# Score stage of a four-layer graph network on one core: a fourth pipeline stage and a new order of ScalarE's work

## The chip, the cores and the metric

The kernel runs on one core of one Trainium2 chip. The metric is the device time of one launch in microseconds (us). The time of the kernel before is the median of three runs; one more execution was taken with the hardware profiler, and every row below is from that one.

## What is computed

The input `x` is 128 graphs of 128 nodes with 128 channels. Four layers follow each other, each with layernorm and relu in front and `x` added behind: a normalised graph convolution, an attention over 256 edges, a spectral filter with the eigenvectors of a Laplacian, and two graph convolutions followed by short LSTMs. The change lies in the first half of the attention layer. Cut to what matters there:

```
h  = relu(layernorm(x))
Xq = h @ W_lin.T ; Xv = h @ W_val.T               # 4 heads of 32 channels
e  = sum_d leaky_relu(Xq[src] + Xq[dst], 0.2) * a  # one score per graph, edge and head
```

## The kernel before

The program is a row of blocks that all engines enter together: matrices of the graph, the order of the edges, the eigenvectors (here the first layer is computed beside them), `scores`, `softmax`, `layers` and `lstms`. `scores` (line 1185) makes the scores of the attention and stores them in a scratch buffer in HBM; `softmax` (line 1324) loads all of them back in one transfer (line 1333) and so starts after the last one is stored.

In `scores` the 128 graphs are 16 pairs k of two lanes l, and a lane is four graphs, 512 columns. The steps of a pair, with the semaphores named as in the code:

- `y` (VectorE, line 1210): batch norm of the first layer's output, into `y[l]`.
- `yT` (TensorE, line 1283): four transposes into `first[l][:, 0, :]`.
- `statistics` (VectorE, line 1216 and lines 316 to 323): `x` is summed and its row statistics taken; ends with `var`.
- `root` (ScalarE, line 1246): square root; `scale` (VectorE, lines 170 to 173, 1181 and 1182): refines it into the layernorm's factor and offset.
- `h` (ScalarE, line 1173, in `normalise`): four relus for each lane, with scale and offset as operands.
- `hT` (TensorE, line 1291): four transposes of `h[l]`; ScalarE copies them to SBUF (line 1256, semaphore `hTk`).
- `qv` (TensorE, line 1296): both projections of the lane; ScalarE evicts one half (lines 1260 and 1261, `qa`) and VectorE the other (lines 1227 and 1228, `qd`).
- `z` (TensorE, line 1303): the sum of source and target for 256 edges, by a product with 0/1 columns; ScalarE evicts it (line 1265, `zk`) and VectorE makes the leaky relu of it in place (line 1233, `leak`).
- `s` (TensorE, line 1309): the scores of four heads; ScalarE evicts them (line 1271, `sk`), and SyncE stores them (line 1319, `stored`).

`piped` (line 90) sets the order: in turn t an engine does its list of steps, a step of stage s for pair t - s. The first turns and the last ones are written out, and those between are a hardware loop. Every engine works through its list strictly in order and waits on semaphores. The PSUM tiles are `first[l]` and `second[l]`, two banks each. In the kernel before, `second[l]` takes the transposes of `h` in its second bank, and after that `qv`, `z` and `s` in turn, so that the transposes of pair k wait until the scores of pair k - 1 have been copied out.

Of the kernel before, what the change touches and what calls it, by code (L numbers as in the profile page):

```python
# [16 lines left out]
ACT = mybir.ActivationFunctionType  # L17
AX = mybir.AxisListType

P = 128  # L20
# [6 lines left out]
PAIR = 2  # L27
# [23 lines left out]
class Link:  # L51
# [7 lines left out]
    def mark(self, ins):  # L59
        ins.then_inc(self.sem, 1)  # L60
        self.n += 1
# [1123 lines left out]
def scores(nc, T, N, B, lane, sb, sem, scratch):  # L1185
# [14 lines left out]
    with nc.Block() as block:  # L1200
        @block.vector
        def _(v):
            link = Link(v, step)
            batchnorm_affine(nc, v, link, T["st2"], T["bn2"], T["L0_g2"], T["L0_be2"], T["L0_b2"], 1, bn_var, bn_sd, tmp, -1.0)

            def run(k, name):
                if name == "y":

                    for l in range(PAIR):
                        nc.vector.tensor_scalar(y[l][:, :], big[:, bass.ds(of_pair(k, l), CH)], T["bn2"][:, 0, 0:1], T["bn2"][:, 1, 0:1],  # L1210
                                                ALU.mult, ALU.add).then_inc(S["y"], 1)
                if name == "statistics":
                    for l in range(PAIR):
                        v.wait_ge(S["yT"], mark(k, l))
                        xs = x[:, bass.ds(of_pair(k, l), CH)]
                        link.mark(nc.vector.tensor_tensor(xs, xs, first[l][:, 0, :], ALU.add))
                    link.sync()
                    v.sem_inc(T["passed_v"], 1)
                    norm_statistics(nc, link, N, x, k).then_inc(S["var"], 1)
                if name == "scale":  # L1220
                    v.wait_ge(S["sd"], k + 1)
                    norm_scale(nc, link, N).then_inc(S["scale"], 1)
                for l in range(PAIR):
                    if name == "qv":
                        v.wait_ge(S["qv"], mark(k, l))
                        qv = second[l][:, 1, :].rearrange("p (b w d) -> p b w d", b=2, w=2)
                        link.mark(nc.vector.tensor_copy(xq[l][:, 2 * P:4 * P].rearrange("p (b d) -> p b d", b=2), qv[:, :, 0, :]))
                        nc.vector.tensor_copy(big[:, bass.ds(of_pair(k, l) + 2 * P, 2 * P)].rearrange("p (b d) -> p b d", b=2),
                                              qv[:, :, 1, :]).then_inc(S["qd"], 1)
                    if name == "z":  # L1230

                        v.wait_ge(S["zk"], mark(k, l))
                        nc.vector.scalar_tensor_tensor(zl[l][:, :], second[l][:, :, :].rearrange("p k c -> p (k c)"), LEAK, zl[l][:, :],
                                                       ALU.mult, ALU.max).then_inc(S["leak"], 1)

            piped(v, 3, [(1, "statistics"), (2, "qv"), (1, "scale"), (0, "y"), (2, "z")], run, link, PAIR + NORM_STATISTICS + NORM_SCALE + PAIR)

        @block.scalar
        def _(a):
            a.wait_ge(bn_var, 1)  # L1240
            nc.scalar.activation(tmp["sd"][:, 0:1], tmp["q"][:, 0:1], ACT.Sqrt).then_inc(bn_sd, 1)

            def run(k, name):
                if name == "root":
                    a.wait_ge(S["var"], k + 1)
                    nc.scalar.activation(N["sd"][:, :], N["q"][:, :], ACT.Sqrt).then_inc(S["sd"], 1)
                if name == "h":

                    a.wait_ge(S["scale"], k + 1)
                    a.sem_inc(T["passed_a"], 1)  # L1250
                    for l in range(PAIR):
                        normalise(nc, N, x, h, k, l).then_inc(S["h"], 1)
                for l in range(PAIR):
                    if name == "hT":
                        a.wait_ge(S["hT"], mark(k, l))
                        nc.scalar.activation(hT[l][:, :], second[l][:, 1, :], ACT.Copy).then_inc(S["hTk"], 1)
                    if name == "qv":
                        a.wait_ge(S["qv"], mark(k, l))
                        qv = second[l][:, 0, :].rearrange("p (b w d) -> p b w d", b=2, w=2)
                        nc.scalar.activation(xq[l][:, 0:2 * P].rearrange("p (b d) -> p b d", b=2), qv[:, :, 0, :], ACT.Copy)  # L1260
                        nc.scalar.activation(big[:, bass.ds(of_pair(k, l), 2 * P)].rearrange("p (b d) -> p b d", b=2), qv[:, :, 1, :],
                                             ACT.Copy).then_inc(S["qa"], 1)
                    if name == "z":
                        a.wait_ge(S["z"], mark(k, l))
                        nc.scalar.activation(zl[l][:, :], second[l][:, :, :].rearrange("p k c -> p (k c)"), ACT.Copy).then_inc(S["zk"], 1)
                    if name == "s":
                        if l == 0:

                            a.wait_ge(S["stored"], k * (16 * PAIR))
                        a.wait_ge(S["s"], mark(k, l))  # L1270
                        nc.scalar.activation(sc[l][:, :], second[l][0:HEADS, :, :].rearrange("p k c -> p (k c)"), ACT.Copy).then_inc(S["sk"], 1)

            piped(a, 3, [(2, "hT"), (2, "qv"), (1, "root"), (2, "z"), (1, "h"), (2, "s")], run)

        @block.tensor
        def _(p):
            def run(k, name):
                for l in range(PAIR):
                    if name == "yT":

                        p.wait_ge(S["y"], mark(k, l))
                        for b in range(GB):
                            last = nc.tensor.transpose(first[l][:, 0, b * P:(b + 1) * P], y[l][:, b * P:(b + 1) * P], ident)
                        last.then_inc(S["yT"], 1)
                    if name == "hT":
                        if not (isinstance(k, int) and k == 0):

                            p.wait_ge(S["sk"], mark(k - 1, l))
                        p.wait_ge(S["h"], mark(k, l))
                        for b in range(GB):  # L1290
                            last = nc.tensor.transpose(second[l][:, 1, b * P:(b + 1) * P], h[l][:, b * P:(b + 1) * P], ident)
                        last.then_inc(S["hT"], 1)
                    if name == "qv":
                        p.wait_ge(S["hTk"], mark(k, l))
                        for b in range(GB):
                            last = nc.tensor.matmul(second[l][:, b // 2, (b % 2) * 2 * P:(b % 2 + 1) * 2 * P], hT[l][:, b * P:(b + 1) * P],
                                                    T["Wqv"][:, :], start=True, stop=True)
                        last.then_inc(S["qv"], 1)
                    if name == "z":
                        p.wait_ge(S["qa"], mark(k, l))  # L1300
                        p.wait_ge(S["qd"], mark(k, l))
                        for b in range(GB):
                            last = nc.tensor.matmul(second[l][:, b // 2, (b % 2) * E:(b % 2 + 1) * E], xq[l][:, b * P:(b + 1) * P], T["GT"][:, :],
                                                    start=True, stop=True)
                        last.then_inc(S["z"], 1)
                    if name == "s":
                        p.wait_ge(S["leak"], mark(k, l))
                        for j in range(2):
                            last = nc.tensor.matmul(second[l][0:HEADS, j, :], T["ahead"][:, :], zl[l][:, j * CH:(j + 1) * CH], start=True, stop=True)
                        last.then_inc(S["s"], 1)  # L1310

            piped(p, 3, [(1, "yT"), (2, "hT"), (2, "qv"), (2, "z"), (2, "s")], run)

        @block.sync
        def _(sp):
            with sp.Fori(0, PAIRS) as k:
                for l in range(PAIR):
                    sp.wait_ge(S["sk"], mark(k, l))
                    sp.dma_start(scratch[bass.ds(k * (PAIR * GB) + l * GB, GB), :, :].rearrange("b h e -> h b e"),
                                 sc[l][:, :].rearrange("h (b e) -> h b e", b=GB)).then_inc(S["stored"], 16)  # L1320
            sp.wait_ge(S["stored"], 16 * PAIR * PAIRS)
# [699 lines left out]
```

## Time and profile before

| | us |
|---|---|
| median of 3 runs | 2188.66 (2187.71 to 2190.32) |
| profiled execution, its own time | 2188.8 |
| its span, first to last instruction | 2187.1 |
| VectorE's first `y` in `scores` starts | 862.54 |
| the load of the scores in `softmax` is issued | 1096.38 |

| engine | busy in the span |
|---|---|
| TensorE matmuls | 1827.2 us (84%) |
| VectorE | 1671.1 us (76%) |
| ScalarE | 1213.1 us (55%) |

In the profile PE is TensorE's matmuls, PEld its weight loads, DVE is VectorE, ACT is ScalarE and SP is SyncE. A float32 matmul shows as two instructions. A row of the timeline merges equal instructions: start, length from the first start to the last end, engine, line, and count. The length of a row contains the tail of the last instruction, so the step from one start to the next is shorter than the row.

### The profile page before, as it was taken

How to read it: one execution, taken by the hardware profiler on the slowest of the kernel's cores; microseconds unless marked ns; L12 is line 12 of the kernel's file. 1: busy time of each engine (PE TensorE's matmuls, PEld its weight loads, DVE VectorE, ACT ScalarE, POOL GpSimd, SP SyncE). 2: the span in 40 equal slices, each digit the busy share in tenths (PEclk: the TensorE clock that was granted, in tenths of full speed). 3: DMA queues.
4: the chain of work that ended last, by engine and by line, in shares of the span. 5: the costliest groups of instructions: out<-in, count | busy, mean ns of one | idle time of the engine just before them, and what ended most of it. 6: DMA issues, size and time to landing. Idle time of an engine off the chain costs nothing. (4 is left out here: it accounts for less than half of the span.)

```text
span 2187.1 us, 35340 instructions
## 1 busy us (share of the span) xinstructions
PE 1827.2 (84%) x9135; PEld 1433.0 (66%) x9135; DVE 1671.1 (76%) x6963; ACT 1213.1 (55%) x2947; POOL 116.9 (5%) x335
## 2 busy tenths in 40 slices
PE   3689888988867781999928999997599999998898
PEld 2577666766623331555526888886488888888788
DVE  5899999999998888677565666664677777777776
ACT  1255555555446671666604666665466666666664
POOL 0001111111000000000011112110000000000000
PEclk7555555555579995999958999999799999999998
DMA  4200000000000000000000000000101100110100
GB/s 114 62 1 0 0 0 0 0 0 0 1 1 1 1 1 0 2 2 2 3 10 10 29 19 27 20 19 30 76 1 39 39 11 30 39 39 1 39 20 20
DMA packets 29401, 38.97 MB, mean 18 GB/s; under 512 B 2749, under 2 KB 21886, under 8 KB 28030
## 3 DMA queue, kind: packets, MB, share of 16 engines
q1 hardware_dynamic: 29310, 37.88, 5.2%
q8 instruction: 42, 0.69, 0.1%
q14 instruction: 49, 0.40, 0.1%
HBM read 20.57 MB, written 17.30 MB: 17 GB/s over the span
## 5 line engine op out<-in xcount | busy, mean ns | idle before, releaser
L1733 ACT ACTIVATE ls_g<-ls_gates,ls_lbias 128x256 f32<-128x256 f32 (+2 forms) x624 | 304.8, 564 | 109.6 <-PE ls_gates L1695 56.2
L1662 PE MATMUL ls_gates<-ls_Xhi,ls_Wih_hi 128*128 128x256 f32 (+2 forms) x624 | 214.7, 356 | 65.0 <-DVE ls_Xhi L1832 45.8
L1662 PE MATMUL ls_gates<-ls_Xhi,ls_Wih_lo 128*128 128x256 f32 (+2 forms) x624 | 210.4, 350 | 0.0
L1662 PEld LDWEIGHTS ls_gates<-ls_Xhi,ls_Wih_hi 128*128 128x128 f32 x624 | 127.9, 205 | 78.8 <-DVE ls_Xhi L1832 50.2
L642 ACT ACTIVATE eig_mu<-eig_pS,tiny 128x1 f32<-128x1 f32 x126 | 33.1, 263 | 243.3 <-PE eig_pS L709 239.1
L1484 ACT ACTIVATE g_lane<-g_B 128x512 f32<-128x512 f32 x128 | 76.4, 597 | 122.9 <-PE g_B L1558 68.5
L1662 PE MATMUL ls_gates<-ls_Xlo,ls_Wih_hi 128*128 128x256 f32 (+2 forms) x624 | 142.9, 347 | 0.7 <-DVE ls_Xlo L1837 0.4
L1779 ACT ACTIVATE ls_g<-ls_c 128x512 f32<-128x512 f32 (+2 forms) x144 | 70.2, 487 | 116.0 <-DVEq L1818 116.0
L716 PE MATMUL eig_pP<-IAQ,eig_u 128*128 128x128 f32 x252 | 95.9, 482 | 46.0 <-DVE eig_u L493 44.1
L1662 PEld LDWEIGHTS ls_gates<-ls_Xhi,ls_Wih_lo 128*128 128x128 f32 x624 | 127.7, 205 | 8.7
L716 PEld LDWEIGHTS eig_pP<-IAQ,eig_u 128*128 128x128 f32 x252 | 60.2, 297 | 102.7 <-DVE eig_u L493 102.7
L709 PEld LDWEIGHTS eig_pS<-eig_c,ones 128*128 128x128 f32 x252 | 60.4, 298 | 93.2 <-DVE eig_c L425 81.4
L681 PE MATMUL eig_pD<-big,L_W 128*128 (+1 forms) x246 | 121.4, 594 | 0.0
L1662 PEld LDWEIGHTS ls_gates<-ls_Xlo,ls_Wih_hi 128*128 128x128 f32 x624 | 107.5, 200 | 14.4 <-DVE ls_Xlo L1837 3.3
L1692 PE MATMUL ls_gates<-ls_Yhi,ls_Whh_hi 128*128 128x256 f32 (+2 forms) x384 | 112.7, 312 | 0.0
L1692 PE MATMUL ls_gates<-ls_Yhi,ls_Whh_lo 128*128 128x256 f32 (+2 forms) x384 | 112.5, 312 | 0.0
L709 PE MATMUL eig_pS<-eig_c,ones 128*128 128x3 f32 x252 | 71.3, 353 | 43.6 <-DVE eig_c L425 32.3
L1173 ACT ACTIVATE g_lane<-x,g_ln_ba,g_ln_ra 128x128 f32 (+1 forms) x256 | 102.5, 480 | 7.2 <-DVE g_ln_ba L1182 7.2
L711 PE MATMUL eig_pX<-IAQ,eig_xm 128*128 128x128 f32 x252 | 93.9, 474 | 0.0
L720 PE MATMUL eig_pQ<-IAQ,eig_u 128*128 128x128 f32 x252 | 93.9, 474 | 0.0
L1832 DVE TENSOR_TENSOR ls_Yhi<-ls_g 128x256 fp32r<-128x256 f32 (+2 forms) x96 | 47.8, 498 | 57.5 <-ACT ls_g L1779 57.5
L869 DVE SCALAR_TENSOR_TENSOR eig_prod<-eig_shifts,eig_d,eig_R 128x64 f32<-128x64 f32 x384 | 91.0, 278 | 0.8
(482 smaller groups left out, 4979.5 us busy)
## 6 DMA issues: line engine op xcount, KB each, us to landing
rest<-x SPq DMA_DIRECT2D x16, 512.0 KB, 2.6
ls_xr<-rest SPq DMA_DIRECT2D x8, 1024.0 KB, 4.6
out<-ls_xr SPq DMA_DIRECT2D x16, 512.0 KB, 3.2
raw_Wih<-in_Wih SPq DMA_DIRECT2D x1, 1024.0 KB, 4.8
raw_Whh<-in_Whh SPq DMA_DIRECT2D x1, 1024.0 KB, 6.8
scratch<-g_lane SPq DMA_DIRECT2D x32, 16.0 KB
g_lane<-scratch SPq DMA_DIRECT2D x1, 512.0 KB, 3.7
L_W<-in_L_W SPq DMA_DIRECT2D x2, 128.0 KB
```

The costliest lines, as they stand in the source:

```text
L681: last = nc.tensor.matmul(pD[j][:, half * 2 * P:(half + 1) * 2 * P], T["L0_W1"][:, j * P:(j + 1) * P], big[:, bass.ds(of_pair(k, l) + half ...
L709: nc.tensor.matmul(pS[:, 0:3], ones[:, :], c3[:, :], start=True, stop=True).then_inc(sums_ready, 1)
L711: nc.tensor.matmul(pX[:, 0:P], xm[:, :].broadcast_to([P, P]), ident, start=True, stop=True).then_inc(xrow_ready, 1)
L716: nc.tensor.matmul(pP[:, 0:P], u[:, :].broadcast_to([P, P]), A, start=True, stop=True).then_inc(prow_ready, 1)
L720: nc.tensor.matmul(pQ[:, 0:P], u[:, :].broadcast_to([P, P]), Qt, start=True, stop=True).then_inc(qrow_ready, 1)
L869: link.mark(nc.vector.scalar_tensor_tensor(prod[:, k, :], x[:, :], d[:, row:row + 1], Rs[:, t + 1, k, :], ALU.subtract, ALU.mult))
L1173: last = nc.scalar.activation(h[lane][:, b * P:(b + 1) * P], x[:, bass.ds(of_pair(k, lane) + b * P, P)], ACT.Relu, bias=N["b"][:, r:r + 1] ...
L1484: nc.scalar.activation(dst(l), banks[l][:, bank, :], func, bias=bias).then_inc(S[kept], 1)
L1662: return nc.tensor.matmul(G[l][:, q, 0:n].rearrange("p (w b) -> p w b", b=LB), Wx[w][:, w0 + q * P:w0 + (q + 1) * P], view(X(i, l, part), ...
L1692: nc.tensor.matmul(G[l][:, q, 0:n], Wh[w][:, w0 + q * P:w0 + (q + 1) * P], Y[l][0][:, 0:n], start=False, stop=False)
L1733: return nc.scalar.activation(g[l][GATE[q]][:, 0:n], G[l][:, GATE[q], 0:n], ACT.Tanh if q == "g" else ACT.Sigmoid, bias=bias[:, (skip - 1) ...
L1779: nc.scalar.activation(g[l][2][:, 0:n], c[l][:, 0:n], ACT.Tanh).then_inc(tanh_ready, 1)
```

## The change

The pipeline of `scores` gets four stages in place of three. What used to be the end of a turn, `s` on TensorE, its eviction on ScalarE and the leaky relu on VectorE, becomes stage 3, done in the turn after. The transposes of `h` go to `first[l][:, 1, :]` in place of `second[l][:, 1, :]`; with that the wait for the score copies of the pair before moves from `hT` to `qv`. ScalarE's steps `h`, `qv` and `s` are split by lane, and its list is written anew. VectorE does the leaky relus first, and `scale` ahead of the eviction of `qv`. `k` in a wait is the pair of the step, as before.

```diff
-            piped(v, 3, [(1, "statistics"), (2, "qv"), (1, "scale"), (0, "y"), (2, "z")], run, link, ...)
+            piped(v, 4, [(3, "z"), (1, "statistics"), (1, "scale"), (2, "qv"), (0, "y")], run, link, ...)

-                if name == "h":
-                    a.wait_ge(S["scale"], k + 1)
-                    a.sem_inc(T["passed_a"], 1)
-                    for l in range(PAIR):
+                for l in range(PAIR):
+                    if name == f"h {l}":
+                        a.wait_ge(S["scale"], k + 1)
+                        a.sem_inc(T["passed_a"], 1)
                         normalise(nc, N, x, h, k, l).then_inc(S["h"], 1)
-                for l in range(PAIR):
                     if name == "hT":
                         a.wait_ge(S["hT"], mark(k, l))
-                        nc.scalar.activation(hT[l][:, :], second[l][:, 1, :], ACT.Copy).then_inc(S["hTk"], 1)
-                    if name == "qv":
+                        nc.scalar.activation(hT[l][:, :], first[l][:, 1, :], ACT.Copy).then_inc(S["hTk"], 1)
+                    if name == f"qv {l}":
...
-                    if name == "s":
+                    if name == f"s {l}":

-            piped(a, 3, [(2, "hT"), (2, "qv"), (1, "root"), (2, "z"), (1, "h"), (2, "s")], run)
+            piped(a, 4, [(2, "hT"), (3, "s 0"), (3, "s 1"), (1, "root"), (2, "qv 0"), (1, "h 0"), (2, "qv 1"), (1, "h 1"), (2, "z")], run)

                     if name == "hT":
-                        if not (isinstance(k, int) and k == 0):
-                            p.wait_ge(S["sk"], mark(k - 1, l))
                         p.wait_ge(S["h"], mark(k, l))
                         for b in range(GB):
-                            last = nc.tensor.transpose(second[l][:, 1, b * P:(b + 1) * P], h[l][:, b * P:(b + 1) * P], ident)
+                            last = nc.tensor.transpose(first[l][:, 1, b * P:(b + 1) * P], h[l][:, b * P:(b + 1) * P], ident)
                     if name == "qv":
                         p.wait_ge(S["hTk"], mark(k, l))
+                        if not (isinstance(k, int) and k == 0):
+                            p.wait_ge(S["sk"], mark(k - 1, l))

-            piped(p, 3, [(1, "yT"), (2, "hT"), (2, "qv"), (2, "z"), (2, "s")], run)
+            piped(p, 4, [(1, "yT"), (2, "hT"), (3, "s"), (2, "qv"), (2, "z")], run)
```

## Rows read from the trace of the kernel before

**Rows 1.** The page: busy time of each engine, and the granted clock in 40 slices.

```profile
PE 1827.2 (84%) x9135; PEld 1433.0 (66%) x9135; DVE 1671.1 (76%) x6963; ACT 1213.1 (55%) x2947; POOL 116.9 (5%) x335
...
PEclk7555555555579995999958999999799999999998
```

**Rows 2.** Stretches: us, busy (instructions) of PE, PEld, DVE, ACT, POOL, clock, DMA, GB/s.

```profile
860.00:874.00 14.00, 5.30 (x23) 4.50 (x24) 10.68 (x42) 4.09 (x11) 0.00 (x0) 0.50 0.00 1
...
900.00:1080.00 180.00, 167.13 (x731) 106.36 (x728) 124.79 (x388) 124.40 (x251) 0.00 (x0) 1.00 0.01 2
...
1250.00:1500.00 250.00, 246.87 (x1632) 201.85 (x1631) 163.19 (x583) 161.25 (x334) 33.42 (x36) 1.00 0.06 25
1500.00:2187.00 687.00, 602.52 (x3400) 549.54 (x3400) 499.80 (x978) 417.90 (x846) 0.00 (x0) 0.93 0.09 29
```

**Rows 3.** Waits from 886 to 1070 us: total us, times, longest.

```profile
PEld g_B L1309 <- DVE g_lane L1233: 23.7, 26, 1.2
...
PE g_B L1291 <- ACT g_lane L1271: 3.3, 14, 0.2
```

**Rows 4.** The timeline of one turn of the loop: start, length, engine, line, count.

```profile
969.62 1.09 PE L1283 MATMUL g_B<-IAQ,g_lane 128*128 128x128 f32 x8
970.42 1.28 DVE L1216 TENSOR_TENSOR x<-x,g_B 128x512 f32 x2 [2.78 <-PE g_B L1283]
...
971.87 3.69 PE L1296 MATMUL g_B<-Wqv,g_lane 128*128 128x256 f32 x16
...
974.30 0.17 DVE L323 TENSOR_SCALAR g_ln_qa<-g_ln_qa 128x8 f32<-128x8 f32 x1
...
975.42 3.69 PE L1303 MATMUL g_B<-GT,g_lane 128*128 128x256 f32 x16
975.59 0.39 ACT L1260 ACTIVATE g_lane<-g_B 128x256 f32<-128x256 f32 x1 [1.07 <-PE g_B L1296]
...
976.14 0.21 ACT L1246 ACTIVATE g_ln_sda<-g_ln_qa 128x8 f32<-128x8 f32 x1
...
977.58 1.00 DVE L1210 TENSOR_SCALAR g_lane<-big,bn 128x512 f32 x2
978.50 1.22 DVE L1233 SCALAR_TENSOR_TENSOR g_lane<-g_B,g_lane 128x1024 f32<-128x1024 f32 x1
979.15 1.02 ACT L1265 ACTIVATE g_lane<-g_B 128x1024 f32<-128x1024 f32 x1 [0.70 <-PE g_B L1303]
979.77 3.60 PE L1309 MATMUL g_B<-g_lane,ahead 128*4 128x512 f32 x8 [0.66 <-DVE g_lane L1233]
980.07 3.17 ACT L1173 ACTIVATE g_lane<-x,g_ln_ba,g_ln_ra 128x128 f32 x8
...
980.21 1.23 DVE L1233 SCALAR_TENSOR_TENSOR g_lane<-g_B,g_lane 128x1024 f32<-128x1024 f32 x1 [0.49 <-ACT g_lane L1265]
...
983.15 1.90 ACT L1271 ACTIVATE g_lane<-g_B 4x1024 f32<-4x1024 f32 x2
```

**Rows 5.** The timeline of the first turns.

```profile
862.54 1.00 DVE L1210 TENSOR_SCALAR g_lane<-big,bn 128x512 f32<-128x512 f32 x2
...
868.88 0.20 DVE L170 RECIPROCAL g_ln_ma<-g_ln_sda 128x8 f32<-128x8 f32 x1 [0.28 <-ACT g_ln_sda L1246]
...
870.25 3.18 ACT L1173 ACTIVATE g_lane<-x,g_ln_ba,g_ln_ra 128x128 f32<-128x128 f32 x8 [1.40 <-DVE g_ln_ba L1182]
...
879.02 3.62 PE L1303 MATMUL g_B<-GT,g_lane 128*128 128x256 f32 x16
...
886.89 1.09 PE L1283 MATMUL g_B<-IAQ,g_lane 128*128 128x128 f32 x8
```

**Rows 6.** The timeline of the last turns, to the load of the scores.

```profile
1065.73 1.09 PE L1283 MATMUL g_B<-IAQ,g_lane 128*128 128x128 f32 x8
...
1085.20 3.62 PE L1303 MATMUL g_B<-GT,g_lane 128*128 128x256 f32 x16
...
1096.38 0.42 SPq L1333 DMA_DIRECT2D g_lane<-scratch  x1
```

More of the change, by code:

```diff
@@ L1234, in run @@
                                                        ALU.mult, ALU.max).then_inc(S["leak"], 1)
-            piped(v, 3, [(1, "statistics"), (2, "qv"), (1, "scale"), (0, "y"), (2, "z")], run, link, PAIR + NORM_STATISTICS + NORM_SCALE + PAIR)
+            piped(v, 4, [(3, "z"), (1, "statistics"), (1, "scale"), (2, "qv"), (0, "y")], run, link, PAIR + NORM_STATISTICS + NORM_SCALE + PAIR)
         @block.scalar
```

## Prediction

> **What bounds the kernel now.** I read the page's busy times first, then the granted clock, then the stretch of the score stage alone, its waits, and one turn of its loop instruction by instruction. Over the whole span no engine is full: TensorE is busiest with 84% [rows 1]. The change touches one block, and the blocks follow each other, so what counts is the way from the first `y` at 862.54 to the load of the scores at 1096.38 [rows 5, 6]: 233.8 us. In its steady part TensorE's row is busy 167.13 of 180 us at a granted clock of 1.00, which is the 2.4 GHz level, while VectorE has 124.79 and ScalarE 124.40 [rows 2]. The reader is to see that TensorE sets the pace there, but with gaps. The thirteen turns from 886.89 to 1065.73 [rows 5, 6] take 13.76 us each.
>
> The waits name the gaps. `s` waits for the leaky relu in every lane: 23.7 us over 26 times on the weight loads; `hT` waits for ScalarE's copy of the old scores, 3.3 us over 14 times [rows 3]. In the turn shown, the sum `z` streams from 975.42, and eight instructions take 1.7 us of it, so its end is near 978.85; `s` can only start at 979.77, because of eviction and leaky relu [rows 4]. TensorE's own work in a turn is short: `qv` to `z` is 3.55 (975.42 less 971.87), `z` the same, `s` about 3.4 (row of 3.60 less a tail of 0.2), and the two transposes 0.87 each (1.09 less the tail): 12.2 us [rows 4]. So some 1.5 us of a turn are gaps, and these are what the change can win.
>
> **The change, part by part.** *s, its copy and the leaky relu one turn later.* The wait of `s` behind `z` goes: the evictions and leaky relus of pair k now have the transposes of the next turn beside them. No instruction is added inside a full turn; but there is one more turn to drain.
>
> *hT into the other tile.* Copy and transposes cost the same, and the wait for the old scores moves to `qv`. A score copy starts some 0.31 after `s` of its lane has streamed (as 978.85 to 979.15 for `z`) and takes about 1.0 (half the row of 1.90) [rows 4]; TensorE has 1.7 of the other lane's `s` or `qv` to do meanwhile, so this wait is covered with 0.4 us to spare. The wait stands behind `hTk` on TensorE's queue, with `z` behind it. SyncE's store, for which the next turn's score copy waits, stays covered too: some 10 us lie between them, while today leaky relu, `s`, copy and the last store together take the 7.8 us from the end of `z`, 1088.6 (1085.20 and 3.4), to the load at 1096.38 [rows 6].
>
> *What is late next.* With TensorE's waits gone I look for the longest ring of waits through the new lists. It runs through VectorE and ScalarE: the leaky relus now stand in front of `statistics`, and the evictions of `z` stand behind both halves of `h`. From one leaky relu of lane 0 to that of the next turn:
>
> - two leaky relus, 1.22 each with 0.08 overlapped (the `y` row from 977.58 is 1.00 long, and yet the next instruction starts at 978.50) [rows 4]: 2.29
> - `x` add to the end of the variance, 970.42 to 974.47 [rows 4]: 4.05
> - root: 0.21 [rows 4] and two handovers of 0.03 to 0.04 (980.17 to 980.21 is one [rows 4]): 0.28
> - `scale` to the first relu, 868.88 to 870.25 [rows 5]: 1.37
> - `h` of lane 0: half of 980.07 to 983.15 [rows 4]: 1.54
> - eviction of `qv` lane 1, 975.59 to 976.14 [rows 4]: 0.55
> - `h` of lane 1: 1.54
> - eviction of `z` lane 0, 979.15 to 980.21, handover included [rows 4]: 1.06
>
> That is 12.68. The rows of `scale` to relu are from a turn that was written out; with a register for the address it may take a little more, so I take 12.75, an estimate. TensorE's own 12.2 lies beneath it. The next ring, leaky relu, `s` of both lanes, score copy, root, `scale`, `h`, eviction, `h`, eviction, sums to 1.27 + 3.41 + 0.31 + 0.92 + 0.24 + 1.37 + 1.54 + 0.55 + 1.54 + 1.06 = 12.2 by the same rows, also below. So a turn falls from 13.76 to 12.75, 1.01 us each.
>
> The other end for the unknown, how much these handovers cost in a loop: nothing over the rows gives 12.6, and 0.11 (scale's handover) at each of the six changes of engine gives 13.0.
>
> The overlap of 0.08 is also where a rule speaks against me. The Trainium skill, page "VectorE: DVE Perf Modes", section "The DRAIN you can't avoid", says that the next VectorE operation does not start until the pipe has emptied. Rows 4 show the leaky relu starting 0.08 before the row in front of it ends, so the trace does not bear this out as the profile counts; it is a rival below.
>
> *The first turns.* Until `y` of pair 3 nothing is different but the end of turn 2: today `z` of pair 0 starts at 879.02, streams for 3.55 to 882.57, and then the wait and `s` take until 886.89 [rows 5]. That is 4.3 us that leave the ramp. VectorE does `scale` in front of `qv` now, but its eviction of lane 0 would end by about 878.5, before `z` can start anyway.
>
> *The last turns.* Today the way from the last `yT` at 1065.73 to the load at 1096.38 is 30.65 [rows 6]. After: one turn of 12.75; one with `hT` 0.87, `s` 3.4, `qv` and `z` 3.55 and 3.4, and some 0.9 in which `s` waits for the leaky relu (eviction and relu 2.3 less 0.5 that ran before and 0.87 of `hT`), 12.2; and then what today follows the end of `z`, 1088.6 to 1096.38, 7.8 [rows 6]. Sum 32.75: 2.1 more.
>
> **Sum.** -4.3, 13 times -1.01 or -13.1, and +2.1: -15.3 us. The profiled execution took 2188.8 and has a span of 2187.1; the median of the runs shown is 2188.66, so the two stand within 0.2 and I take the difference from the median: 2173.4 us. Between the ends of the ring, 12.6 and 13.0, it goes from 2171.5 to 2176.6, and the runs before spread by 2.6. A measurement can tell this kernel from no change at about 0.2%, 4.4 us.
>
> **The rivals.**
> *TensorE becomes the bound.* If handovers overlap more than I think, a turn is 12.2: 13 x 1.56 = 20.3 in place of 13.1, 2166.2 us. For it: all rings lie within 0.5 us. Against: the ring's terms are nearly all starts and ends in one queue, with nothing to overlap.
> *No overlap on VectorE.* The leaky relus cost 2.45 and not 2.29: 13 x 0.16 = 2.1 us more, 2175.5. This is the page's rule, told above; rows 4 speak against it.
> *The gap only moves.* ScalarE's evictions stand behind eight relus. If that made a turn 13.76 again, only ramp and drain would count, 2.2 us: 2186.5, no change. It needs 1.0 us of waits in a ring where I find none.
> *Slower: the clock.* TensorE's clock is below full after this block, 0.93 on average from 1500 to 2187 [rows 2], with dips in the slices of the page [rows 1]. Those spells at half speed follow from when the engine pauses, and everything behind the block now comes 15 us earlier. A mean of 0.93 over 687 us is 96 us at the lower level, 1.2 GHz, if there are only the two levels of rows 2. Each us more at it costs up to half a us of work, so it eats the gain when the spells grow by 31 us, a third. At 50 us more the time would be 2198. Against: the runs before agree within 2.6 us. The score stage itself starts with 0.50 while TensorE is busy 5.30 of 14.00 us, and holds 1.00 with its gaps [rows 2]; the gaps get smaller. From 1250 to 1500 TensorE is busy 246.87 of 250 at 1.00 [rows 2], so more work in a row doesn't lower it. The Trainium skill, page "TensorE: Matmul & The Clock Gate", section "What's actually happening", has the clock follow how busy the engine has been; by that the block itself is safe.
>
> **How the numbers follow.** Forecast 0.73; no overlap 0.10; TensorE bound 0.10; the gap only moves 0.04; slower 0.03. The first three are faster by over 0.2%: 0.93; same 0.04; slower 0.03. The range of 2165 to 2180 takes in the ends of the ring, both neighbouring rivals and the spread of the runs; the other two cases stay outside.
>
> **What would show it.** Starts of `yT` (line 1283 before) 12.75 us apart in the loop. The weight load of `s` no longer waits for the leaky relu in each turn. ScalarE goes from the last relu of lane 1 into the eviction of `z` lane 0 without idle time, and VectorE's first leaky relu waits for that eviction, about 2.5 us in each turn; after it VectorE does not idle until it waits for the root. TensorE waits about 0.5 us before `z`, now for `qd`. If the steps are 12.2 and TensorE has no gap, the ring was drawn too long; if they are over 13.1, a handover or a queue costs what no row here shows. If the block ends 15 us earlier but the total does not, it is the clock behind it.

## The result, and the profile after

The changed kernel takes 2173.28 us, median of 4 runs (2171.59 to 2174.83), against 2189.49 (2187.71 to 2190.59) for the kernel before; the ratio is 0.9927, with a 95% interval from 0.9915 to 0.9938. That is 16.2 us or 0.7% faster. The forecast was 2173.4. It was counted from the 2188.66 that the kernel before had in three runs; with the fourth run its median is 2189.49, so the gain is 16.2 where 15.3 was forecast, and that the two times lie within 0.1 us is luck. On another chip, later, the same kernel took 2173.18 against 2189.77.

The profiled execution took 2174.02 us and has a span of 2172.3. The page of the changed kernel answers to rows 1: the same work in a shorter span.

```profile
PE 1826.3 (84%) x9135; PEld 1437.7 (66%) x9135; DVE 1668.1 (77%) x6963; ACT 1212.5 (56%) x2947; POOL 116.9 (5%) x335
...
PEclk9975555555579996999959999999899999999998
```

TensorE's busy time fell by 0.9 us only; what changed is the gaps. A stretch of the steady part, with the columns of rows 2, shows them nearly gone: 138.94 of 140 us are busy, where before it was 167.13 of 180 [rows 2].

```profile
900.00:1040.00 140.00, 138.94 (x617) 91.70 (x616) 104.39 (x331) 104.77 (x210) 0.00 (x0) 1.00 0.01 3
```

One turn of the loop in the timeline, to be laid beside rows 4. Line 1281 is now `yT`, 1286 `hT`, 1307 `s`, 1294 `qv`, 1301 `z`; on ScalarE 1263 evicts `z`, 1269 `s`, 1258 and 1259 `qv`.

```profile
971.90 1.91 ACT L1263 ACTIVATE g_lane<-g_B 128x1024 f32<-128x1024 f32 x2
...
972.44 1.04 PE L1281 MATMUL g_B<-IAQ,g_lane 128*128 128x128 f32 x8
972.95 2.36 DVE L1233 SCALAR_TENSOR_TENSOR g_lane<-g_B,g_lane 128x1024 f32<-128x1024 f32 x2 [2.42 <-ACT g_lane L1263]
...
974.28 3.60 PE L1307 MATMUL g_B<-g_lane,ahead 128*4 128x512 f32 x8
...
975.22 1.27 DVE L1216 TENSOR_TENSOR x<-x,g_B 128x512 f32 x2
...
976.20 1.01 ACT L1269 ACTIVATE g_lane<-g_B 4x1024 f32<-4x1024 f32 x1 [1.16 <-PE g_B L1307]
...
977.81 3.72 PE L1294 MATMUL g_B<-Wqv,g_lane 128*128 128x256 f32 x16
977.92 1.01 ACT L1269 ACTIVATE g_lane<-g_B 4x1024 f32<-4x1024 f32 x1 [0.70 <-PE g_B L1307]
...
979.09 0.17 DVE L323 TENSOR_SCALAR g_ln_qa<-g_ln_qa 128x8 f32<-128x8 f32 x1
979.30 0.21 ACT L1246 ACTIVATE g_ln_sda<-g_ln_qa 128x8 f32<-128x8 f32 x1 [0.37 <-DVE g_ln_qa L323]
979.54 0.20 DVE L170 RECIPROCAL g_ln_ma<-g_ln_sda 128x8 f32<-128x8 f32 x1 [0.28 <-ACT g_ln_sda L1246]
...
981.01 1.65 ACT L1173 ACTIVATE g_lane<-x,g_ln_ba,g_ln_ra 128x128 f32 x4 [0.51 <-DVE g_ln_ba L1182]
981.08 0.41 DVE L1228 COPY big<-g_B 128x256 f32 x1
...
981.64 3.69 PE L1301 MATMUL g_B<-GT,g_lane 128*128 128x256 f32 x16
...
982.57 0.36 ACT L1258 ACTIVATE g_lane<-g_B 128x256 f32<-128x256 f32 x1
982.83 0.37 ACT L1259 ACTIVATE big<-g_B 128x256 f32 x1
983.09 1.64 ACT L1173 ACTIVATE g_lane<-x,g_ln_ba,g_ln_ra 128x128 f32 x4
984.63 1.01 ACT L1263 ACTIVATE g_lane<-g_B 128x1024 f32<-128x1024 f32 x1
```

The reader is to see a ring. The leaky relus start at 972.95, after 2.42 us of waiting for ScalarE's eviction; the `x` add follows at once, at 975.22; the variance ends at 979.26 and the root starts at 979.30; the relus start at 981.01; the eviction of `qv` lane 1 (982.57), the second relus (983.09) and the eviction of `z` (984.63) follow each other without a gap, and the next leaky relu waits for that eviction. No queue in this chain has slack. The other ring of the prediction, through `s` and the score copies, is shorter: the second score copy ends at 978.93, and the root starts only when the variance has ended, 0.37 later. So it is in every turn:

```profile
ACT g_ln_sda L1246 <- DVE g_ln_qa L323: 4.3, 12, 0.4
```

(waits from 890 to 1040 us, with the columns of rows 3). TensorE, beside it, waits only before `z`: from `qv` to `z` it is 3.83 (981.64 less 977.81) where rows 4 have 3.55, since `z` waits for VectorE's half of the eviction, which ends at 981.49.

The ends of the block, with the waits as the timeline shows them, answer to rows 5 and 6:

```profile
864.14 1.00 DVE L1210 TENSOR_SCALAR g_lane<-big,bn 128x512 f32<-128x512 f32 x2
...
875.74 3.72 PE L1294 MATMUL g_B<-Wqv,g_lane 128*128 128x256 f32 x16
...
880.03 3.69 PE L1301 MATMUL g_B<-GT,g_lane 128*128 128x256 f32 x16 [0.57 <-DVE big L1228]
...
883.56 1.04 PE L1281 MATMUL g_B<-IAQ,g_lane 128*128 128x128 f32 x8
...
1048.76 1.04 PE L1281 MATMUL g_B<-IAQ,g_lane 128*128 128x128 f32 x8
...
1081.42 0.42 SPq L1331 DMA_DIRECT2D g_lane<-scratch  x1
```

| stretch | before [rows 5, 6] | after | difference | forecast |
|---|---|---|---|---|
| first `y` to `yT` of the third pair | 24.35 | 19.42 | -4.93 | -4.3 |
| 13 turns, `yT` of the third pair to the last | 178.84 | 165.20 | -13.64 | -13.1 |
| last `yT` to the load | 30.65 | 32.66 | +2.01 | +2.1 |
| block | 233.84 | 217.28 | -16.56 | -15.3 |

The block starts 1.60 us later in this execution, in code that the change does not touch, and what follows it takes 0.16 longer (2172.3 less 1081.42, against 2187.1 less 1096.38). So the span is 14.8 us shorter; both kernels' runs spread by some 3 us.

### The profile page after: what moved, and what is told of

Read it like the earlier page. It is cut to its first block and busy times, and to the rows that moved or that the text cites. A ratio compares the mean times of both kernels' runs of the same rounds, so it can differ in the third digit from the quotient of the medians.

```text
span 2172.3 us, 35368 instructions
## 1 busy us (share of the span) xinstructions
PE 1826.3 (84%) x9135; PEld 1437.7 (66%) x9135; DVE 1668.1 (77%) x6963; ACT 1212.5 (56%) x2947; POOL 116.9 (5%) x335
## 5 line engine op out<-in xcount | busy, mean ns | idle before, releaser
L1173 ACT ACTIVATE g_lane<-x,g_ln_ba,g_ln_ra 128x128 f32 (+1 forms) x256 | 104.1, 481 | 14.8 <-DVE g_ln_ba L1182 14.8
```

Of the source, the lines that this page charges most:

```text
L1173: last = nc.scalar.activation(h[lane][:, b * P:(b + 1) * P], x[:, bass.ds(of_pair(k, lane) + b * P, P)], ACT.Relu, bias=N["b"][:, r:r + 1] ...
```

## The experiments

Ten more kernels ran, one of them twice, and the changed kernel once more. The theory that they test is the ring; its main rivals are that TensorE sets the turn, and that one part of the change alone brings the gain. "Turn" is the distance of the `yT` starts from the third pair to the last, divided by 13; with five stages the first of these 13 distances holds a turn without `s`, and the other 12 are taken.

**The order of ScalarE.** Evictions of `qv` and `z` in front of both halves of `h`.

```diff
-piped(a, 4, [(2, "hT"), (3, "s 0"), (3, "s 1"), (1, "root"), (2, "qv 0"), (1, "h 0"), (2, "qv 1"), (1, "h 1"), (2, "z")], run)
+piped(a, 4, [(2, "hT"), (3, "s 0"), (3, "s 1"), (1, "root"), (2, "qv 0"), (2, "qv 1"), (2, "z"), (1, "h 0"), (1, "h 1")], run)
```

> ScalarE's list has the evictions of qv and z in front of both halves of h; all else is as in the changed kernel. Ring theory (a ring of waits through VectorE and ScalarE sets the turn, and the order of ScalarE decides its length): h now follows the last z of TensorE and the transposes of the next turn wait for it, so the ring is hT 0.9, s 3.4, qv and z 3.5 each, 0.3, eviction 1.0, h 3.1: some 15.4 us a turn against 12.71, and about 2213 us in all; more if TensorE's clock falls in the gaps. Rival (the fourth stage and the other tile alone bring the gain, ScalarE has slack with 9 us of work in a turn): 12.7 to 13.0 a turn, 2173 to 2178 us.

Measured: 2239.08 us in one run, a turn of 17.08. The rival is out: with the evictions in front of the relus, as the kernel before has them, the change is a loss of 49 us. In the trace TensorE now waits for the relus before `hT`, and the granted clock of the stretch is 0.90:

```profile
900.00:1080.00 180.00, 150.96 (x578) 89.86 (x579) 100.75 (x317) 101.86 (x203) 0.00 (x0) 0.90 0.01 2
```

```profile
969.96 0.66 PE L1286 MATMUL g_B<-IAQ,g_lane 128*128 128x128 f32 x4 [1.77 <-ACT g_lane L1173]
...
971.50 1.11 PE L1286 MATMUL g_B<-IAQ,g_lane 128*128 128x128 f32 x4 [0.89 <-ACT g_lane L1173]
972.54 4.73 PE L1307 MATMUL g_B<-g_lane,ahead 128*4 128x512 f32 x8
```

The ring gave 15.4. (The terms listed with it add up to 15.7: only the transposes of lane 1 stand behind the last relus, some 0.5 and not 0.9.) A clock of 0.90 is a fifth of the time at the lower level, 3.4 us of a turn, in which TensorE does 1.7 us less; 15.4 and 1.7 are the 17.1 measured. The rows show it: `s` is 4.73 long where it is 3.60 in the changed kernel, and the transposes of lane 1 take 1.11 where those of lane 0 take 0.66.

**The order of VectorE.** Its eviction of `qv` in front of `scale`.

```diff
-piped(v, 4, [(3, "z"), (1, "statistics"), (1, "scale"), (2, "qv"), (0, "y")], run, link, ...)
+piped(v, 4, [(3, "z"), (1, "statistics"), (2, "qv"), (1, "scale"), (0, "y")], run, link, ...)
```

> VectorE's list has its eviction of qv in front of scale, as before the change; all else is as in the changed kernel. Ring theory: scale then waits for TensorE's qv of lane 1, and h, the second eviction of qv and z wait behind it on ScalarE; about 15.2 us a turn, some 2211 us. Rival (the place of a 0.8 us eviction on an engine with 10 us of work in a turn does not matter): under 13.2 a turn, under 2180 us.

Measured: 2235.03 in one run, a turn of 16.95, again at a clock of 0.90 from 900 to 1080, so the same 1.7 stands on top of 15.2. The reader sees the cause in two lines of its timeline: the relus wait for `scale`, and `z` of lane 1 for the eviction behind them.

```profile
900.00:1080.00 180.00, 153.25 (x601) 101.21 (x600) 102.37 (x320) 101.23 (x200) 0.00 (x0) 0.90 0.01 2
```

```profile
964.43 1.65 ACT L1173 ACTIVATE g_lane<-x,g_ln_ba,g_ln_ra 128x128 f32 x4 [3.20 <-DVE g_ln_ba L1182]
...
966.66 3.57 PE L1301 MATMUL g_B<-GT,g_lane 128*128 128x256 f32 x8 [2.67 <-ACT big L1259]
```

An exchange of two steps on an engine that is busy 75% of the time costs 62 us, some 22 of them (13 times 1.7) by the clock.

**The other tile alone**, in the kernel before: `hT` into `first[l][:, 1, :]`, the wait for `sk` at `qv`, three stages.

> The kernel before with the other tile for the transposes of h alone, and the wait for the score copies moved to qv; three stages and the old lists. Ring theory: hT no longer waits some 0.5 us for the score copy, but ScalarE's copy of hT stands behind the score copies in its list, so qv is no earlier: 13.75 us a turn, the time of the kernel before, 2189 within 2. Rival (the wait of hT was a gap of its own): 0.4 to 0.5 us a turn less, 2182 us.

Measured: 2189.61 against 2189.91, ratio 0.9999 (0.9990 to 1.0009), a turn of 13.79. The wait of `hT` is gone and nothing is gained, since the same ScalarE that copies the scores must then copy `hT`; in the trace `hT` runs through in one piece and `qv` waits 0.34 us for that copy:

```profile
955.24 1.04 PE L1288 MATMUL g_B<-IAQ,g_lane 128*128 128x128 f32 x8
...
956.61 3.72 PE L1296 MATMUL g_B<-Wqv,g_lane 128*128 128x256 f32 x16 [0.34 <-ACT g_lane L1256]
```

**Four stages with the old tile.** `hT` back in `second[l][:, 1, :]` with its wait for `sk`, and, on TensorE and ScalarE,

```diff
-piped(p, 4, [(1, "yT"), (2, "hT"), (3, "s"), (2, "qv"), (2, "z")], run)
+piped(p, 4, [(1, "yT"), (3, "s"), (2, "hT"), (2, "qv"), (2, "z")], run)
-piped(a, 4, [(2, "hT"), (3, "s 0"), (3, "s 1"), (1, "root"), ...
+piped(a, 4, [(3, "s 0"), (3, "s 1"), (2, "hT"), (1, "root"), ...
```

> Four stages, but the transposes of h in the old tile, with their wait for the score copies; s goes in front of hT on TensorE, and the score copies in front of the copy of hT on ScalarE, since it could not run otherwise. Ring theory: TensorE waits for the score copy between s and hT and again for the copy of hT in each turn, which costs what the fourth stage brings: about 13.9 us a turn, 2191 us. Rival (the tile has little to do with it, as the stage takes away the wait for the leaky relu): 12.7 to 13.0, 2173 to 2178 us.

Measured: 2188.87 against 2189.91, ratio 0.9994 (0.9984 to 1.0004), a turn of 13.70. TensorE now waits in both places, for the score copy before the transposes of lane 1 and for the leaky relu before `s`:

```profile
972.60 0.65 PE L1289 MATMUL g_B<-IAQ,g_lane 128*128 128x128 f32 x4 [0.59 <-ACT g_lane L1269]
...
981.51 2.74 PE L1307 MATMUL g_B<-g_lane,ahead 128*4 128x512 f32 x6 [0.46 <-DVE g_lane L1233]
```

So neither the tile without stage and lists nor the stage with its lists but the old tile brings anything; the other tile lets `hT` and its copy go ahead of `s` and the score copies. The new lists without the fourth stage did not run.

**More TensorE work.** The four transposes of `h` of lane 0 done twice.

```diff
-                        for b in range(GB):
+                        for b in [*range(GB), *range(GB)] if l == 0 else range(GB):
```

> The changed kernel with the four transposes of h of lane 0 done twice, 0.43 us more of TensorE in each turn. Ring theory: TensorE has about 0.5 us of gaps in a turn, and its work fits in; at most 0.1 us a turn more, 2173 to 2175 us. Rival (TensorE's queue sets the turn now, and its gaps are only handovers): 0.43 a turn, 6.9 more, 2180 us.

Measured: 2174.74, a turn of 12.81: 0.43 us of work costs 0.10. In this kernel TensorE has no gap at all (first row below), so it sets the turn, and without the added 0.43 its own work would be 12.38.

**More work in the ring.** Two reciprocals of 128x8 in front of `scale`, each with its wait.

> The changed kernel with two more reciprocals of 128x8 in front of scale on VectorE, which are overwritten; with the wait behind each 0.24 us apiece, 0.48 in a turn. Ring theory: scale is in the ring, so all of it shows, 13.2 us a turn, 16 x 0.48 or 7.7 more, 2181 us. Rival (TensorE sets the turn): nothing or 0.1 a turn, 2173 to 2175 us.

Measured: 2180.28, a turn of 13.18: 0.48 of work costs 0.475. This shows directly that `scale` is in the ring. No run changes the leaky relus or the statistics; that they are links of it is read from the waits in the trace.

**More VectorE work outside the ring.** `y` done twice.

> The changed kernel with y done twice on VectorE, 0.95 us more in each turn, at the end of its list where it then waits for the eviction of z. Ring theory: y is outside the ring, and VectorE idles 2.4 us there; no change in the loop, at most 1 us in the first turns, 2173 to 2175 us. Rival (VectorE's work sets the turn): 16 x 0.95, 15 more, 2188 us.

Measured: a turn of 12.71, no change, for 0.95 us more VectorE work in each. The total is 2176.02, 1 us over what was expected: the first turns, where `y` is in the way of pair 0, take 21.5 us in place of 19.4. The wait of the leaky relu for ScalarE is where the work went: 28.9 us in the changed kernel from 890 to 1040, 16.5 here, both 12 times.

**Less work in the ring.** The four operations that refine the root left out, so that the factor is the reciprocal of ScalarE's root.

> The changed kernel without the four operations that refine the square root in the score stage's layernorm, 0.8 us less between root and h in each turn (the layernorm's factor is then the plain reciprocal of ScalarE's root). Ring theory: the ring falls to 11.9, and TensorE with 12.2 us becomes the bound; 12.2 a turn, 7 to 8 less in all, 2165 to 2166 us. Rival (another queue lies at 12.7): no change, 2173 us. If the ring had nothing below it, 11.9 a turn and 2160 us.

Measured: 2165.71, a turn of 12.38. Of the 0.8 us only 0.33 came out, and TensorE is then busy 130.00 of 130 us. So there is a floor under the ring, and it is TensorE, at 12.38 and not at 12.2. That the total still came out as expected, 7.6 us less, is luck: the turns give 4.3 of it, the first and last turns 2.1, and the rest lies outside the block. The stretches of the kernels with more transposes, with `y` twice and without refinement, in this order; the second still has its gaps:

```profile
900.00:1030.00 130.00, 130.00 (x606) 88.89 (x604) 96.55 (x309) 95.00 (x191) 0.00 (x0) 1.00 0.01 3
```

```profile
900.00:1030.00 130.00, 128.98 (x568) 84.01 (x567) 107.51 (x330) 96.49 (x192) 0.00 (x0) 1.00 0.01 3
```

```profile
900.00:1030.00 130.00, 130.00 (x598) 89.56 (x597) 91.76 (x266) 101.12 (x204) 0.00 (x0) 1.00 0.01 3
```

**A fifth stage.** The relus one stage after root and scale, which cuts the ring with all the work in place.

```diff
-                    if name == "hT":
+                    if name == f"hT {l}":
...
-piped(v, 4, [(3, "z"), (1, "statistics"), (1, "scale"), (2, "qv"), (0, "y")], run, link, ...)
+piped(v, 5, [(4, "z"), (1, "statistics"), (3, "qv"), (0, "y"), (1, "scale")], run, link, ...)
-piped(a, 4, [(2, "hT"), (3, "s 0"), (3, "s 1"), (1, "root"), (2, "qv 0"), (1, "h 0"), (2, "qv 1"), (1, "h 1"), (2, "z")], run)
+piped(a, 5, [(3, "hT 0"), (2, "h 0"), (4, "s 0"), (3, "hT 1"), (4, "s 1"), (3, "qv 0"), (2, "h 1"), (1, "root"), (3, "qv 1"), (3, "z")], run)
-piped(p, 4, [(1, "yT"), (2, "hT"), (3, "s"), (2, "qv"), (2, "z")], run)
+piped(p, 5, [(3, "hT"), (1, "yT"), (4, "s"), (3, "qv"), (3, "z")], run)
```

> Five stages: h becomes stage 2, so that root and scale of a pair no longer stand in the same turn as its relus; hT, qv and z are stage 3, s and the leaky relu stage 4; scale is last on VectorE, and ScalarE's list is hT 0, h 0, s 0, hT 1, s 1, qv 0, h 1, root, qv 1, z. Ring theory: the ring through scale and h is cut, and TensorE's own 12.2 us set the turn; a turn more to fill and drain costs some 1 to 3 us; 6 us less than the changed kernel in all, 2167 us. Rival (handovers on TensorE are longer than they look, or the fifth stage costs as much as it brings): 2172 to 2176 us.

Measured: 2170.88, a turn of 12.38, with TensorE busy throughout, and two starts of `yT` behind it:

```profile
890.00:1035.00 145.00, 145.00 (x658) 99.42 (x656) 111.53 (x357) 109.64 (x223) 0.00 (x0) 1.00 0.01 3
```

```profile
973.41 1.04 PE L1281 MATMUL g_B<-IAQ,g_lane 128*128 128x128 f32 x8
...
985.78 1.04 PE L1281 MATMUL g_B<-IAQ,g_lane 128*128 128x128 f32 x8
```

The theory is right in that TensorE now sets the turn, but its turn is the 12.38 of the kernels above and not 12.2, which is some 2.2 of the missing 3.6: the whole is 2.4 us less than the changed kernel in place of 6. (The 12.29 in the expectation below is the mean with the turn without `s` in it, 11.16.) Since this compares two jobs, both ran again on one chip, with a third that adds four matmuls on constants ahead of the transposes of pair 0 and four behind them.

> The changed kernel itself, on the same chip as the two kernels that follow: 2173 us, 12.7 us a turn.

> The kernel with five stages once more, beside the changed kernel on one chip. Ring theory as measured so far (12.29 a turn against 12.71, but some 2 to 3 us more to fill and drain): 2170 to 2171, 2 to 3 us less than the changed kernel. Rival (the first measurement was a difference of chips): no difference.

> The kernel with five stages, and four matmuls of 128x256 on constants before TensorE's first transposes of the block and four after the transposes of pair 0, into a tile that is not in use yet; their results are overwritten. In the changed kernel's trace TensorE is idle 4 us before either place and the clock is 0.50 up to 875. Theory that the first turns lose time to the lower clock: it rises earlier, 2 to 3 us less than five stages alone, 2168. Rival (the first turns are set by VectorE's chain from y to scale, not by TensorE): no difference; if the extra matmuls get in the way of the transposes, 1 to 3 us more.

Measured: 2173.18 (2171.18 to 2174.05) for the changed kernel, 2170.20 (2168.92 to 2170.64) for five stages, 2170.05 (2167.61 to 2171.79) with the extra matmuls, five runs each. The five-stage kernel is 3.0 us faster than the changed one; none of its five runs there reaches any of the other's, though the intervals of their ratios to the kernel before, 0.9899 to 0.9926 and 0.9913 to 0.9940, overlap. It and its variant with the extra matmuls are the fastest versions found with the whole computation in them. Its block takes 214.53 us from `y` to the load against 217.39: the last 12 turns give 4.1 back (12.38 against 12.72), and all before and behind them takes 1.3 more. The clock can account for that: in both its profiles it was still 0.50 from 875 to 880, and 1.00 there in both profiles of the changed kernel, and the row of `qv` of pair 0 is 5.23 long where it is 3.72 in the changed kernel:

```profile
875.00:880.00 5.00, 5.00 (x17) 4.13 (x16) 4.65 (x19) 2.68 (x7) 0.00 (x0) 0.50 0.00 0
```

```profile
877.10 5.23 PE L1294 MATMUL g_B<-Wqv,g_lane 128*128 128x256 f32 x16
```

```profile
875.00:880.00 5.00, 4.43 (x21) 3.62 (x20) 3.38 (x13) 4.05 (x13) 0.00 (x0) 1.00 0.00 0
```

(two views of five stages again, then the changed kernel again). The extra matmuls raised the clock at once, but it did not last; the stretches are of that kernel:

```profile
862.00:866.00 4.00, 3.02 (x18) 2.25 (x16) 3.53 (x13) 0.00 (x0) 0.00 (x0) 0.99 0.00 0
...
870.00:875.00 5.00, 3.77 (x15) 2.98 (x16) 4.55 (x24) 2.99 (x8) 0.00 (x0) 0.50 0.00 2
875.00:880.00 5.00, 4.53 (x19) 3.43 (x19) 4.72 (x21) 4.72 (x14) 0.00 (x0) 0.93 0.00 0
```

The clock was full from 862 to 866, and half again from 870 to 875, after TensorE had been busy 1.12 of the 4 us from 866 to 870. It was back from 875 to 880, where it was not without the extra matmuls, and in its one profiled execution the block is 1.15 us shorter (213.38). The medians of five runs that spread by 4.2 us are the same, so the expected 2 to 3 us did not come, and whether 1 us did stays open. Whether a filler that bridges all the pauses of the first turns would bring them was not tried.

## Why the prediction was right, point by point

**The total.** The sum was right to 0.9 us, the distance of the two gains, partly because misses cancelled: the turn came out 0.04 better than forecast, the first turns at a like clock 0.7 worse (below).

**What bounded the kernel.** The gaps of TensorE around `s`: right. They cost 1.05 us a turn more than the ring that took their place.

**The parts.** That the wait for the scores is covered behind `hTk`: right, `qv` starts at 977.81, after `s` has streamed from 974.28 for 3.5, and the first score copy ended 0.60 earlier, at 977.21. That the weight load of `s` would no longer wait for the leaky relu was not right; the wait is short and TensorE's matmuls hide it (waits from 890 to 1040 us; before, 23.7 in 26 [rows 3]):

```profile
PEld g_B L1307 <- DVE g_lane L1233: 6.1, 24, 0.3
```

The experiments add what the prediction did not say, that the tile has no value without the stage, nor the stage without the tile.

**What is late next.** The ring was right, and in its terms. With the prediction's sum on the left and the turn above on the right: leaky relus 2.29 and 2.27; `x` add to variance 4.05 and 4.04; root 0.28 and 0.28; `scale` to the first relu 1.37 and 1.47; `h` 1.54 and 1.56; eviction of `qv` 0.55 and 0.52; `h` 1.54 and 1.54; eviction of `z` to the leaky relu 1.06 and 1.05. The allowance of 0.07 was an estimate that the rows bear out in size and place: 0.10 more from `scale` to the relu in the loop, and 1.37 again in the first turn, which is written out (870.47 to 871.84). That the register for the address is the reason is not shown. The turn is 12.71, forecast 12.75. The added 0.48 in the ring that cost 0.475, and 0.95 beside it that cost nothing, show that `scale` is in it and `y` is not. The ends given for the ring do not follow from its rows: with nothing over them it is the 12.68 of the sum and not 12.6, and it changes engine four times and not six, so 0.11 at each gives 13.1 and not 13.0.

**TensorE beneath it.** Mis-sized: 12.2 was reckoned, and 12.38 measured in each of the three kinds of kernel where it sets the turn (more transposes less their 0.43, no refinement, five stages). In the kernel without refinement `s` takes 3.53 to the start of `qv` and not 3.4, `hT` 0.97 to the start of `s` and not 0.87, and `z` 3.45 and not 3.55. The rival in which TensorE becomes the bound was priced at 2166.2 and would have been 13 x 0.18, 2.3 us, later. The gap before `z` is 0.28 and not 0.5 for the same reason.

**The overlap on VectorE.** From the first leaky relu to the `x` add it is 2.27 where two of 1.22 make 2.44, so each lets the next start 0.08 early, as in rows 4. Without that overlap, the price that the rival had, the turn would have been 12.87; the rows decide against it. The Trainium skill, page "VectorE: DVE Perf Modes", section "The DRAIN you can't avoid", says that the next operation does not start until the pipe is empty, and also that one that is not held starts earlier. Which of the two these leaky relus are, no run here separates.

**The first turns.** -4.93 and not -4.3. The part that was reckoned, `z` of pair 0 to the next `yT`, went from 7.87 [rows 5] to 3.53, which is -4.34. The other 0.59 lies ahead of it, from the first `y` to `z` of pair 0: 16.48 [rows 5] and 15.89. Two things meet there that were not in the forecast. The clock was full when `qv` of pair 0 ran in this execution, and its row of 16 matmuls is 3.72 long; in the profile of the kernel before it is 4.79 long, at a clock of 0.82 from 875 to 880. That is not the change's doing: the kernel with the other tile alone has 3.72 too. The lines are of the kernel before and of the other tile alone:

```profile
874.40 4.79 PE L1296 MATMUL g_B<-Wqv,g_lane 128*128 128x256 f32 x16
```

```profile
873.80 3.72 PE L1296 MATMUL g_B<-Wqv,g_lane 128*128 128x256 f32 x16
```

Against that, `z` of pair 0 now waits 0.57 for VectorE's eviction behind `scale`, of which the prediction said that it would be over in time. It ended about when the prediction said, but with a full clock `z` could have started 15.17 after the first `y`, as with the other tile alone. There the first turns take 23.03, so at a like clock they gain 3.6 and not 4.3; the 4.93 has 1.3 of luck with the clock in it.

**The last turns.** +2.01 for +2.1.

**The clock behind the block**, the rival on the slower side: what follows the block takes 1090.88 against 1090.72 us. It did not happen there. But a lower clock did come up inside the block, in the two kernels with a worse order.

## What to carry to other kernels

When the busiest engine has gaps, write down the chain of waits through the in-order queues from one instruction to the same one in the next turn, once for every ring that closes, with starts and ends from the trace; the longest is the new turn, and it need not touch the busiest engine. A deeper pipeline can be worth nothing until the queues' orders and the buffers that tie them are changed with it: here stage and tile each gave 0 without the other, and one step out of order on an engine that is busy three quarters of the time lost 60 us. Once a ring is found, a next step is to cut it by moving one of its links into another stage, which gave 3.0 us here; count a turn more to fill and drain against it. Take the turn from distances between full turns only, and reckon the next bound as carefully as the ring: it decides what cutting the ring is worth.

## What the runs showed of the hardware that was not expected

Waits of TensorE of 2 to 3 us in a turn cost more than themselves. With 1.8 and 0.9 us of waits before `hT` in a turn of 17 us (evictions first), and with 2.7 us before `z` in the other kernel (`qv` ahead of `scale`), the granted clock of the stretch was 0.90, and the turn 1.7 us longer than the chain of waits at full clock. In the kernel before, with some 1.4 us of gaps in 13.76 (less the 12.38 of TensorE's own), it stayed at 1.00 [rows 2]. The Trainium skill, page "TensorE: Matmul & The Clock Gate", section "What's actually happening", has the clock depend on how busy the engine has recently been; the traces agree, with 150.96 and 153.25 busy of 180 us at 0.90, and 167.13 of 180 [rows 2] and 138.94 of 140 at 1.00.
